# Three-layer graph network: path chosen once, layer crossings reordered, edge work one pair ahead instead of two

**Profile.** How to read it: one execution, slowest core, us unless ns; L and a number is a source line. 1 busy time by engine, 2 the same in 40 slices (tenths; PEclk the granted TensorE clock), 3 DMA queues, 4 the chain that set the end, 5 groups by cost and what they waited for, 6 DMA issues and landing times.

```text
span 2945.3 us, 99291 instructions
## 1 busy us (share of the span) xinstructions
PE 2818.4 (96%) x21396; PEld 2632.9 (89%) x21397; DVE 2713.0 (92%) x9187; ACT 2779.6 (94%) x8330; POOL 1243.4 (42%) x1057
## 2 busy tenths in 40 slices
PE   2999999999999799999999999999899999999999
PEld 1888888888888699999999999999799999999998
DVE  4999999999999699999999999999588888888888
ACT  2999999999999799999999999999699999999999
POOL 3222222222220356666666666640544444444441
PEclk9999999999999899999999999999899999999999
DMA  3888888888887699999999999997899999999998
GB/s 83 237 264 260 258 259 259 260 260 259 260 259 242 189 280 273 276 275 279 272 276 279 279 272 276 278 276 237 243 303 308 307 305 313 303 307 306 306 307 277
DMA packets 575462, 792.39 MB, mean 269 GB/s; under 512 B 56759, under 2 KB 347058, under 8 KB 575346
## 3 DMA queue, kind: packets, MB, share of 16 engines
q1 hardware_dynamic: 534218, 675.06, 74.8%
q0 software_dynamic: 40928, 115.88, 14.0%
q10 hardware_dynamic: 200, 0.20, 0.0%
HBM read 469.96 MB, written 320.96 MB: 269 GB/s over the span
## 4 chain that ended last, share of the span: by engine, by line
PE 64%; ACT 14%; SPq 8%; issue 6%; DMA 4%; DVE 3%; ACTq 0%; POOL 0%; DVEq 0%; POOLq 0%
PE ps_z L834 17%; PE ps_z L843 12%; PE ps_z L815 12%; PE ps_z L811 7%; ACT n_hT L952 6%; ACT z_sq L982 5%; PE ps_m L834 4%; PE ps_t L794 4%; PE ps_t L781 3%; PE ps_m L843 3%; SPq L581 3%; DMA rows_in<-z 2%; SPq L504 2%; SPq L582 2%; PE ps_m L794 1%
## 5 line engine op out<-in xcount | busy, mean ns | idle before, releaser
L952 ACT ACTIVATE n_hT<-ps_t,shift_c,scale_c 128x256 f32<-128x256 f32 x1564 | 1096.4, 901 | 12.7 <-PE ps_t L794 11.0
L843 PE MATMUL ps_z<-wT,n_hT 128*128 128x128 f32 (+1 forms) x4692 | 824.7, 311 | 3.0 <-ACT n_hT L952 1.7
L973 ACT ACTIVATE z_sb<-ps_z 128x512 f32<-128x512 f32 (+1 forms) x782 | 727.2, 930 | 42.4 <-PE ps_z L843 29.9
L975 ACT ACTIVATE z_sq<-ps_z 128x512 f32<-128x512 f32 (+1 forms) x782 | 730.5, 934 | 0.0
L843 PEld LDWEIGHTS ps_z<-wT,n_hT 128*128 128x128 f32 x4692 | 676.3, 191 | 59.2 <-ACT n_hT L952 12.9
L815 PE MATMUL ps_z<-win,sel 96*128 96x256 f32 (+1 forms) x3128 | 671.0, 337 | 0.0
L679 POOL DMA_INDIRECT edge_rows<-z,idx_ring x330 | 544.0, 1648 | 205.2 <-POOL idx_ring L674 141.5
L674 POOL COPY idx_ring<-src_col 128x2 int32 x246 | 269.7, 1096 | 675.0 <-DVE e_h_rows L1194 437.8
L952 ACT ACTIVATION_READ_ACCUMULATOR n_hT<-ps_t,shift_c,scale_c (+1 forms) x782 | 544.3, 883 | 0.0
L1278 DVE TENSOR_TENSOR acc_sq<-acc_sq,z_sq 128x512 f32<-128x512 f32 (+1 forms) x782 | 530.0, 678 | 12.2 <-ACT z_sq L975 11.4
L815 PEld LDWEIGHTS ps_z<-win,sel 96*128 96x128 f32 x3128 | 469.7, 190 | 24.1
(11 more groups left out here) (181 smaller groups left out, 6429.8 us busy)
## 6 DMA issues: line engine op xcount, KB each, us to landing
z<-z_sb SPq DMA_DIRECT2D x390, 512.0 KB
rows_in<-z SPq DMA_DIRECT2D x390, 512.0 KB
win<-y SPq DMA_DIRECT2D x782, 96.4 KB
y<-y_sb SPq DMA_DIRECT2D x196, 257.0 KB, 4.4
x_sb<-in_x SPq DMA_DIRECT2D x195, 256.0 KB, 3.3
x_sb<-in_x POOLq DMA_DIRECT2D x195, 256.0 KB
out_dram<-z_sb SPq DMA_DIRECT2D x195, 256.0 KB
win<-y SPq DMA_DIRECT2D x391, 48.4 KB
```

Source lines behind the costliest of these rows:

```text
L843: mm = pe.matmul(ps[0:q, j * W:(j + 1) * W], hT, wT[:, 2 * l + (kind == "n"), c, 0:W], start=(kind == "e" and j == 0 and c == 0), stop=(j ...
L952: ins = act.activation(r.hT_sb[:, v, c, :, 0:q], a, ACT.Relu, bias=shift_c[:, l - 1, c:c + 1], scale=scale_c[:, l - 1, c:c + 1], accum_out ...
L973: act.activation(z_sb[0:q, u, :], ps_z[v][0:q, :], ACT.Copy).then_inc(r.out, 1)
L975: act.activation(z_sq[0:q, v, :], ps_z[v][0:q, :], ACT.Square).then_inc(r.sq, 1)
```

**Timings so far.**

| what | value |
|---|---|
| time, median of 3 runs | 2944.89 us (2943.55 to 2945.22) |
| profiled execution | 2947.04 us, span 2945.3 us |
| busy share of the span, TensorE / VectorE / ScalarE / GpSimd | 96% / 92% / 94% / 42% |
| layer one, 100 to 900 us: TensorE busy, DMA share | 799.42 of 800 us, 0.86 |
| layer two, 1120 to 1800 us: TensorE busy, ScalarE busy, DMA share | 680.00 of 680 us, 680.00 us, 0.93 |
| layer three, 2500 to 2900 us: TensorE busy, ScalarE busy, DMA share, GB/s | 379.74 of 400 us, 387.69 us, 0.99, 306 |
| 2064 to 2070, 2070 to 2076, 2076 to 2082 us: DMA share | 0.27, 0.39, 0.51 |
| start: first block products of layer one begin | 79.37 us |
| start: five VectorE steps after the flag (L1140 to L1144) | 41.50 to 44.06 us |
| crossing to layer two: last product of layer one ends, batch moments ready, first edge turn begins, first block product begins | 963.34, 968.24, 974.86, 1000.11 us |
| crossing to layer three: last product ends, gathered rows land, first edge turn ends, first block turn begins | 2063.49, 2072.55, 2073.36, 2099.96 us |
| messages `y` stored: median from issue to landing | 4.4 us |

**Computes.**

```python
def _mean_agg(x, src, dst, n):
    msg_sum = jax.ops.segment_sum(x[src], dst, num_segments=n)
    cnt = jax.ops.segment_sum(jnp.ones((src.shape[0], 1), x.dtype), dst, num_segments=n)
    return msg_sum / jnp.maximum(cnt, 1.0)

def _sage_conv(x, src, dst, Wl, bl, Wr):
    return _mean_agg(x, src, dst, x.shape[0]) @ Wl.T + bl + x @ Wr.T

h = jnp.maximum(_layernorm(x, axis=-1), 0.0)
h = _sage_conv(h, src, dst, Wl0, bl0, Wr0)
h = jax.nn.relu(_batch_norm(h, gamma0, beta0))
h = _sage_conv(h, src, dst, Wl1, bl1, Wr1)
h = jax.nn.relu(_batch_norm(h, gamma1, beta1))
h = _sage_conv(h, src, dst, Wl2, bl2, Wr2)
return x + jax.nn.log_softmax(h, axis=-1)
```

**Modification.**

- The flag is read once per engine; both branches then hold all three layers. Five counts that only the careful path uses move into it.
- `AHEAD` is 1; the gap between a store and its check shrinks by one iteration. Blocks 0 and 1 wait only for pair 0 to be stored, blocks 2 and 3 for pair 1.
- In layers two and three GpSimd asks for rows of blocks 0 to 5 before the gathers, and SyncE for those of blocks 6 and 7 before any message store. TensorE turns three blocks, then runs eight spare matmuls, before the edge work; ScalarE copies these three before the edges. The first three pairs use the idle `ps_z` banks, and in layer two VectorE writes their messages.
- The loads of 97 rows of edges are split into 96 rows and one. The first twelve blocks of `x` are asked for before the flag is known. Two clearings go from VectorE to GpSimd, the rounded identity from VectorE (in the first crossing) to ScalarE (at the start).

```diff
-    AHEAD = 2
+    AHEAD = 1
+    FIRST_BLOCKS = 2
+    WARM = 8
+    EVEN = (PAIRS - 1) // 16 * 16
...
-        STORE = [AHEAD * EVERY + w + 4 for w in WINDOW]
+        STORE = [AHEAD * EVERY + w + 3 for w in WINDOW]
...
+        def all_layers(eng, apart, layer, careful_first=None):
             with eng.If(apart > 0):
+                if careful_first:
+                    careful_first()
+                for l in range(3):
+                    layer(l, True)
             with eng.Else():
+                for l in range(3):
+                    layer(l, False)
...
+        def product_bank(r, kind, i, v):
+            return ps_z[i] if kind == "e" and is_first(i) and i > 0 else r.products[v % len(r.products)]
...
+        def load_edges(eng, a, shift, t, s):
+            eng.dma_start(t[0:EVEN, :], a[shift:EVEN * ROW + shift].rearrange("(r c) -> r c", c=ROW)).then_inc(s, 16)
+            eng.dma_start(t[EVEN:PAIRS - 1, :], a[EVEN * ROW + shift:(PAIRS - 1) * ROW + shift].rearrange("(r c) -> r c", c=ROW)).then_inc(s, 16)
+            eng.dma_start(t[PAIRS - 1:PAIRS, 0:LAST_ROW - shift], a[(PAIRS - 1) * ROW + shift:E].rearrange("(r c) -> r c", r=1)).then_inc(s, 16)
...
# SyncE
+            for i in range(0, ROWS0, 2):
+                two_blocks(sp, x, x_rows, CIN, i, i, x_loaded[i // 2])
...
                 def messages_stored(i, u, t, v, w):
+                    if isinstance(i, int) and i < 2:
+                        return
                     sp.wait_ge(e.stored[v], e.kept(v, w + 1))
...
                     def load(i, u, t, v, w):
+                        if not alone and isinstance(i, int) and i in (0, FIRST_BLOCKS):
+                            sp.wait_ge(e.stored[i // FIRST_BLOCKS], e.kept(i // FIRST_BLOCKS, 1))
                         after(sp, n.prod, i, slots)
...
+                if l > 0 and not alone:
+                    request_rows(U, 0)
...
# GpSimd
+                if l > 0:
+                    if l == 2:
+                        pool.wait_ge(node[1].turned, BLOCKS)
+                    for c in range(U // 2):
+                        pool.wait_ge(node[l - 1].stored[c], node[l - 1].two_moved(2 * c, 1))
+                        two_blocks(pool, z_dram[l - 1], n.rows_in, K_IN[l], 2 * c, 2 * c, rows_first[c])
...
# TensorE
-                if SPLIT[l]:
-                    pe.wait_ge(s_w_parts, 3)
+                if l > 0 and not alone:
+                    pe.wait_ge(s_ident_r, 1)
+                    turn, product = stages(node[l], "n")
+                    for i in range(R):
+                        turn(i, i, 0, i, 0)
+                    for n in range(WARM):
+                        pe.matmul(ps_z[0][:, 0:HID], ident[:, :], wT[:, 0, 0, :], start=True, stop=True)
...
# ScalarE
+                if l > 0 and not alone:
+                    act.wait_ge(s_bn_ready, l)
+                    for i in range(R):
+                        turned_rows(node[l], "n", i, i)
...
# VectorE
+                if l == 1 and not is_first(i):
+                    return
                 dve.wait_ge(r.prod, i + 1)
...
-                        dve.tensor_copy(ident_r[:, :], ident[:, :]).then_inc(s_w_parts, 1)
```

More of the change, by code:

```diff
@@ L43, in gnn_kernel @@
     assert BODY % U == 0 and BODY % WINDOWS == 0 and BODY % ROWS0 == 0 and EVERY % 2 == 0 and BLOCKS % 2 == 1
+    assert AHEAD == 1 and FIRST_BLOCKS < EVERY
     assert CIN == P and COUT == P and HID == 2 * P and N % 2 == 0 and PAIRS <= P
@@ L208, in gnn_kernel @@
         s_w_parts = sem("s_w_parts")
+        s_ident_r = sem("s_ident_r")
         s_meta = sem("s_meta")
@@ L334, in gnn_kernel @@
             node[l].sq = sem(f"n{l}_sq")
-        S_CONST = 17
+        S_CONST = 21
         BN_MOMENTS = 3
@@ L346, in gnn_kernel @@
         META_LINE = 16
-        META_INV = 25
-        META_COLS = 26
-        META_START = 27
+        META_INV = 23
+        META_COLS = 24
+        META_START = 25
         FLAG_READY = 6
@@ L441, in pipeline, with passes, is_first, skip_first @@
                     s.run(n)
-        def passes(eng, apart, edge_stages, node_stages, between=None, body=U):
-            with eng.If(apart > 0):
[L448 to L452, removed]
-            with eng.Else():
-                pipeline(eng, [pairs(o, fn, EVERY) for _, o, fn in edge_stages] + node_stages(False), BODY)
+        def passes(eng, alone, edge_stages, node_stages, between=None, body=U):
+            if not alone:
+                pipeline(eng, [pairs(o, fn, EVERY) for _, o, fn in edge_stages] + node_stages(False), BODY)
+                return
+            if edge_stages:
+                pipeline(eng, [pairs(o, fn) for o, _, fn in edge_stages if o is not None])
+            if between:
+                between()
+            pipeline(eng, node_stages(True), body)
+        def all_layers(eng, apart, layer, careful_first=None):
+            with eng.If(apart > 0):
+                if careful_first:
+                    careful_first()
+                for l in range(3):
+                    layer(l, True)
+            with eng.Else():
+                for l in range(3):
+                    layer(l, False)
+        def is_first(i):
+            return isinstance(i, int) and i < R
+        def skip_first(fn):
+            def later(i, u, t, v, w):
+                if not is_first(i):
+                    fn(i, u, t, v, w)
+            return later
+        def product_bank(r, kind, i, v):
+            return ps_z[i] if kind == "e" and is_first(i) and i > 0 else r.products[v % len(r.products)]
         def free(eng, s, value):
@@ L475, in rows_here @@
                 return r.loaded[u // 2], (t + 1) * 16
-            return r.loaded[u // 2], r.here(i, u, t, r.layer - 1)
+            if isinstance(i, int) and i < U:
+                return rows_first[u // 2], r.layer * 16
+            return r.loaded[u // 2], r.here(i, u, t - 1, 0) + (r.layer - 1) * (r.twos(u // 2) - 1) * 16
         block = ctx.enter_context(nc.Block())
@@ L517, in _ @@
             sp.wait_ge(s_meta, META_DST)
-            sp.dma_start(dst_rows_dram[0:PAIRS, :], dst_f[0:PAIRS, :]).then_inc(s_dstf, 16)
+            for r in (slice(0, EVEN), slice(EVEN, PAIRS)):
+                sp.dma_start(dst_rows_dram[r, :], dst_f[r, :]).then_inc(s_dstf, 16)
             for m, w in enumerate(W_ALL):
@@ L537, in _ @@
                 sp.wait_ge(s_sorted, 1)
-                sp.dma_start(dst_rows_dram[0:PAIRS, :], dst_f[0:PAIRS, :]).then_inc(s_dstf, 16)
-                sp.wait_ge(s_dstf, 48)
+                for r in (slice(0, EVEN), slice(EVEN, PAIRS)):
+                    sp.dma_start(dst_rows_dram[r, :], dst_f[r, :]).then_inc(s_dstf, 16)
+                sp.wait_ge(s_dstf, 80)
                 flat = dst_rows_dram.rearrange("r c -> (r c)")
@@ L550, in _, with layer @@
             apart = runs_apart(sp)
-            for l in range(3):
+            def layer(l, alone):
                 e, n = edge[l], node[l]
@@ L570, in load_rows, with request_rows @@
                 def load_rows(i, u, t, v, w):
+                    if isinstance(i, int) and i < n.slots + 2 * (l > 0 and not alone):
+                        return
+                    request_rows(i, u)
+                def request_rows(i, u):
                     for s in (n.rows, n.rows_act) if l == 0 else (n.turned,):
@@ L589, in store_blocks @@
                                n.stored[u // 2], store=True)
-                passes(sp, apart, [(0, STORE[l], store_messages), (None, AHEAD * EVERY + WINDOW[l], messages_stored)],
+                if l > 0 and not alone:
+                    request_rows(U, 0)
+                passes(sp, alone, [(0, STORE[l], store_messages), (None, AHEAD * EVERY + WINDOW[l], messages_stored)],
                        lambda with_more: [rows_of_x(14, load_rows, True) if l == 0 else two((14, 8, 10)[l], load_rows), windowed((6, 5, 8)[l] if with_more else WINDOW[l], load_window(window_slots(with_more), window_rows(with_more)), with_more), two(0, store_blocks)],
@@ L595, in _ @@
                     sp.wait_ge(n.stored[c], n.all_moved(c))
+            all_layers(sp, apart, layer)
         @block.gpsimd
@@ L705, in pool_stages @@
                     return [blocks(5, load_more)] * with_more + [two(5, load_x)] * (l == 2)
-                passes(pool, apart, [(0, STORE[l] + (21, 15, 15)[l], gather)], pool_stages)
+                passes(pool, alone, [(0, STORE[l] + (21, 15, 15)[l], gather)], pool_stages)
+            all_layers(pool, apart, layer)
         @block.tensor
@@ L804, in product @@
                             pe.wait_ge(r.win[u], r.window(u, t, window_slots(with_more)))
-                        ps = r.products[v % len(r.products)]
-                        after(pe, r.out if kind == "e" else (r.sq if l < 2 else r.top), i, len(r.products))
+                        ps = product_bank(r, kind, i, v)
+                        if kind == "e" and isinstance(i, int) and i <= R:
+                            if i == R:
+                                pe.wait_ge(r.out, 1)
```

(81 more changed lines are left out.)

29 lines of the change are left out of this document (16 added, 13 removed).

**Estimate beforehand.** TensorE was taken to bound layers one and two, the DMA layer three. Gains of 17 us at the start and 10 us at each crossing made 37 us: 2908 us, range 2893 to 2926.

**Outcome.** Faster: a run takes 1.1% less time than it did.

The changed kernel takes 2912.92 us (median of four executions, 2907.01 to 2913.88) against 2945.05 us before: a ratio of 0.9887, 95% interval 0.987 to 0.9904, so 32.1 us less. The profiled execution, 2907.01 us with a span of 2905.3 us, is the fastest of the four. The two traces differ by 40.0 us of span; the 5 to 7 us between the profiled execution and the other three are not placed, since those have no trace.

What follows compares the result with a forecast made beforehand.

Steps and rivals of the forecast that it cites:

- the three places that were named: The start and the crossings to layers two and three, where the forecast put the whole gain: 17, 10 and 10 us.
- Start: From kernel start to layer one: faster edge load, VectorE work off the path, one gather round fewer; 17 us less.
- The split of the edge loads of 97 rows: At the start: the 14.43 us load, split evenly, was put near 5 us, 9 us less.
- The lead of one pair: At the start: one pair less ahead removes one gather round, 65.08 less 58.23, 6.9 us.
- VectorE steps and clearings off the path: At the start: five VectorE steps leave the path, 2.5 us, and two clearings about 1 us.
- something else ending last: At the start: an allowance for other work finishing last, leaving 17 us of gain there.
- Crossing to layer two: Issue gap 2.5 us, first window waiting for an earlier store about 5 us, faster window load; sum 10 us.
- The 3.56 us ahead of the first edge turn: Crossing to layer two: issue gap put behind the branch and rounded identity; most should go, 2.5 us.
- Crossing to layer three: Between layers two and three: store some 4 us earlier, and rows already there through an idle DMA; sum 10 us.
- the 6.5 us for the 2 MB: Crossing to layer three: 2 MB moved into an idle DMA, worth 6.5 us at 306 GB/s, the layer being DMA-bound.
- steady stretches to keep their times: Inside all three layers: the engines setting the pace are left alone by the change, so no gain there.
- The other side: Layer three: SyncE waits at 98 message stores, 1.2 us each, 118 us, near 3026 us; slower by over 0.2%: 0.04.

**Why the prediction was right, and where it was wrong.**

The total was right: 2908 us was forecast, 2912.9 us was measured, down from 2945.1 us. The start and the first crossing were about right, the second crossing gave a third of what was expected, and layer three, which was to keep its time, did not. That the total came so close is in part luck: by the two traces the three places that were named gave 31.3 of the 37 us forecast, and the three layers, put at nothing, gave 8.7 us more.

**The main cause of the gain.** It has three parts of like size, each in another place: the start (16.2 us of the 40.0 us between the two traces, 9.9 of them from the split edge loads), the crossing to layer two (11.4 us, half from storing one pair ahead instead of two) and layer three (10.5 us, 6.4 of them from the place of the message store in SyncE's order). The dearest single part to take back was one number: with the gap between message store and check at four iterations again, all else as changed, the kernel took 2929.9 us, 17.0 us more. With a lead of two pairs, as before, it took 2919.3 us (6.4 more); with the edge loads unsplit 2917.0 us (4.1 more than the changed kernel's median, 6.6 more than a run on the same chip whose stretches equal the changed kernel's within 1.5 us). Without the early request for blocks 6 and 7 it took 2910.5 us, so that part brought nothing. What a stretch is worth in the traces does not add up to these times: the traces with two pairs of lead and with unsplit loads are 17.7 and 13.8 us longer than the changed kernel's, the medians 6.4 and 4.1, since the traced execution is the fastest one of the changed kernel and the slowest one with either undoing.

**Start: right in sum.** 17 us was forecast, 16.2 came. The split of the edge loads of 97 rows was put at 9 us; with the loads in one piece the first block product came 9.9 us later (72.84 us against 62.93). The 14.43 us that the prediction read as one load span three of 97 rows, asked for between 1.98 and 3.12 us. "As if few engines shared the rows" was read off the rate. The trace of the kernel before bears it out: with these three loads in flight, from 7 to 14 us, the DMA share is 0.07 at 24 GB/s, about one engine's work out of 16. Its DMA throughput over the first 30 us, in slices of 0.75 us:

```profile
GB/s 0 0 0 1 4 12 20 26 145 25 23 25 25 25 23 24 23 23 24 23 25 148 197 251 280 339 285 77 2 2 46 51 44 172 290 39 101 138 12 134
```

The one slice that stands out ahead of 15 us, 145 GB/s from 6.00 to 6.75 us at a DMA share of 0.50, follows the load of `prev_i`, 96 rows in one transfer, asked for at 5.05 us. No row that the prediction names stands behind its 5 us for an evenly split load: they were the author's estimate. What the runs show in their place is a last edge load of 2.64 us on the chain (`prev_i`, from 3.75 us), edge data in at 6.4 us instead of 17.8, and up to 219 GB/s at a DMA share of 0.70 (4.50 to 5.25 us). Why a transfer of 97 rows goes slower than one of 96 is not shown. The lead of one pair was put at 6.9 us here, a whole gather round, and was worth 3.3 (66.18 us with a lead of two). VectorE's work on statistics and rows held nearly 9 us at the end of the chain before the first product and now holds the last 12, so part of it had been hidden beside the round that left. The remaining 3 us were forecast as 3.5 us of VectorE steps and clearings off the path. The two clearings (L1103, L1113) stood on the chain of waits of the kernel before with 0.50 us each. In the changed kernel neither they nor the five steps after the flag are on the chain; their worth was not tried alone. The terms summed to 19.4 us, and the 2.4 us taken off for something else ending last made up for most of the lead's miss of 3.6.

**Crossing to layer two: right in size.** 10 us was forecast, 11.4 came. The lead was put at 5 us and measured 5.7 (31.07 us with two pairs against 25.35). The 3.56 us ahead of the first edge turn, in which TensorE waited for nothing that the profile shows, went to 0.05 us between gather and turn, and a window load on the chain took 3.85 us where one had taken 6.64. Neither was undone alone. Turning and copying three blocks early, with eight spare matmuls, brought 2.0 us of the crossing: without them it took 26.4 us instead of 24.3, at a granted clock of 0.68 instead of 0.93 (early request for blocks 6 and 7 left out in both).

**Crossing to layer three: the wrong step.** The prediction summed 10 us from a store going out 4 us earlier and from 2 MB moved into an idle DMA, 6.5 us "at 306 GB/s", because "the layer is DMA-bound". The crossing gave 3.7 us (28.4 to 24.7), nearly all of it the lead (28.26 us with two pairs). The store came as forecast: the one that the first window waits for went out 14.6 us after layer two's end instead of 18.3, and the window was asked for at 19.4 us instead of 22.2. The term that failed is the 6.5 us for the 2 MB, of which the crossing shows nothing. With the request for a quarter of them left out nothing was lost (2910.5 us, layer three 844.5 us); the other three quarters were not left out, so their worth to layer three stays open.

**Layer three: the step that failed.** "I expect the steady stretches to keep their times" fell: layer three went from 853.5 to 843.0 us. A DMA share of 0.99 was read as the limit. The same share stands beside the faster pace, with 305 to 308 GB/s before and 307 to 313 after, so it told only that transfers were always in flight. ScalarE's busy time does not tell either: 194.9 of 200 us before, 195.3 after. That a busy share near the whole says which engine sets the pace, as was put ahead of the prediction, does not hold here. What held the pace was SyncE, which issues every load and store of that layer but those of GpSimd: over 780 us of it, the gaps of over 0.2 us between its instructions sum to 7.4 us, nearly all at the turn of its loop, so it hardly waited. That alone does not make it the limit, for the gaps are as small after the change (8.9 us in 770); the chain of waits does, of which SyncE's lines held over a quarter before and 0.3% after, and so does the store moved alone, below.

Each message store was followed by a register load for the next window, and that load took 0.68 us on average instead of 0.27 to 0.28. The row request behind it went out late, and TensorE waited 41 times, 25.5 us in all, for rows. With a gap of three iterations between store and check the store stands ahead of a row request, and the four register loads of each pair take 0.19 us less, 19 us over 98 pairs; ScalarE's lines then fill three quarters of the chain, which is why only part of the 19 us is gained. Moving that one store in SyncE's order, in the kernel before and with every other engine's order kept, removed the wait for rows altogether and took layer three to 847.1 us. This shows SyncE's order as the cause of 6.4 us, 6.0 of them between the eleventh block and the 381st (804.7 us before, 798.8 with the store moved, 797.2 in the changed kernel). Whether the slow load itself or the row request's place behind it counts was not separated. Of the further 4.1 us to 843.0 us, 1.6 lie between those blocks and 2.3 ahead of them; they come with the rest of the change. In the old kernel the move alone gave 4.9 us back in the crossing and brought no clear gain (ratio 0.9992, 0.9983 to 1.0002); in the changed kernel, with one pair of lead and the first rows already asked for, the crossing did not grow.

**The other side.** The prediction feared that SyncE, with less lead, would wait at each message store. That did not come: in the steady part of layer three each of some 90 checks took 0.02 us, in the changed kernel and with the gap of four iterations, and in the changed kernel the gaps of over 0.2 us between SyncE's instructions sum to 8.9 us in 770 us of layer three.

**Not foreseen: layer one lost 3.4 us.** GpSimd now asks for layer two's first rows, three requests of 512 KB at 870.86 us, right behind its last gather, though it has nothing else to do until 954 us. TensorE then stood idle for 2.15 us, behind a VectorE stage that had waited 3.7 us for windows. Two stretches of 20 us of the changed kernel, at that point (length; busy time of TensorE, its weight loads, VectorE, ScalarE and GpSimd; granted TensorE clock, DMA share, GB/s):

```profile
860.00:880.00 20.00, 20.00 (x105) 17.31 (x103) 17.81 (x81) 18.77 (x51) 6.19 (x7) 1.00 0.88 253
880.00:900.00 20.00, 17.86 (x85) 14.87 (x84) 18.26 (x82) 17.06 (x46) 0.00 (x0) 0.91 0.90 289
```

Before, TensorE was busy for all of 880 to 900 us at a DMA rate of 259 GB/s. In the 6 us in which TensorE fell idle, 876 to 882, the DMA moved 362 GB/s at a share of 1.03, against 291 GB/s and 0.91 before, which fits the requested rows landing just then. After the idle time the granted clock was lower, 0.50 from 884 to 887 us and 0.91 over the whole of 880 to 900 us: three groups of TensorE's work took 1.77, 0.64 and 1.80 us instead of 1.03, 0.38 and 1.03, or 1.8 us more. Idle time and lower clock together make up the loss; that the requests caused the idle time is not shown. All five experiments on the changed kernel kept these requests, show a dip within 20 us of that place and take 888.3 to 890.2 us for layer one; the old kernel with the store moved has no dip and takes 885.0. A run with only the requests moved later was not made.

**Open.** Why three of the four executions of the changed kernel took 2912 to 2914 us and the profiled one 2907 us (their granted clocks were 0.989 to 0.991 and 0.995, but with unsplit loads the slowest execution had the highest clock, 0.994); why a register load behind a message store is slow.

**What to carry to other kernels.**

In layer three the order in which SyncE issues the transfers held the pace: one message store moved in it took the layer from 853.5 to 847.1 us. Where the chain of waits runs over one engine's issue lines, count what each of its instructions takes by what stands ahead of it, before a DMA share near 1 is taken for the limit. Then move one instruction alone, since busy shares and the lack of gaps looked the same on both sides here. Where a transfer opens a chain, read its rate and the DMA share while it is in flight: three loads of 97 rows stood at 23 to 25 GB/s and 0.07 here, as 96 rows and one they reached 219 GB/s, and the first block product came 9.9 us earlier. Before bytes are moved into an idle stretch, ask what waited for them: the 512 KB asked for early here brought nothing that could be measured, and other early requests stood beside a stall of 2.15 us, though that they caused it was not tested.

**What the hardware showed that was not expected.**

In layer three a register load on SyncE from SBUF took a median of 0.27 to 0.28 us. Right behind a store of 256 message rows it averaged 0.68 us in the kernel before and 0.71 us with the gap of four, 1.25 us at the most; behind a row request or an output store it averaged 0.27 us in the kernel before, and 0.32 and 0.34 us in the changed kernel. Three loads of 97 rows of 1 KB moved at 23 to 25 GB/s in all, at a DMA share of 0.07; as 96 rows and one they reached 219 GB/s, at a share of 0.70. In the crossing to layer three the granted clock averaged 0.72 over 24.7 us, with the eight spare matmuls in it (0.70 before); in the crossing to layer two it was 0.93, and 0.75 before.
